# Statistics and up projections of a gated masked matmul as partial tiles of the PE array, with a fourth base tile in the first stage

### What does this kernel compute?

```python
def _layernorm(x, axis=-1, eps=1e-5):
    m = jnp.mean(x, axis=axis, keepdims=True)
    v = jnp.var(x, axis=axis, keepdims=True)
    return (x - m) / jnp.sqrt(v + eps)

# x [2, 8192, 4096]; weight, mask, W_base [4096, 4096]; lora_A [16, 8, 4096];
# lora_B [16, 4096, 8]; router_W [16, 4096]; active = 4 of 16 experts
xn = _layernorm(x)
block_mask = mask.reshape(nb, 32, kb, 32).astype(jnp.float32).sum(axis=(1, 3)) > 0
s = jnp.einsum('bsk,nk->bsn', xn, weight * elem_mask)     # elem_mask: block_mask repeated 32 x 32

y = jnp.einsum('bth,oh->bto', xn, W_base) + b_base
z = jnp.einsum('bth,erh->bter', xn, lora_A[active])
contribs = jnp.einsum('bter,eor->bteo', z, lora_B[active]) * 2.0
logits = (jnp.einsum('bth,eh->bte', xn, router_W) + router_b)[..., active]
alpha = softmax(jnp.log(domain_prior[active] + 1e-12) + logits, axis=-1)
g = silu(y + jnp.einsum('bteo,bte->bto', contribs, alpha))
out = x + s * g
```

### Which lines change?

A fourth base tile joins the first stage: its weights go, cast, into the upper two ring buffers (`wb3`), which the ring uses only after that tile's last base matmul, and its matmuls run one token block late. The statistics matmuls use 64 columns of the array each, even chunks in the lower half and odd ones in the upper half of one bank; the transposing matmul against `fold` adds the halves. The sums over squares go to the same halves. Row sums of the first four base tiles and the first four masked tiles come from 32 one-column matmuls each (`tile_sum`) and no longer from trees on VectorE. `dg` and the ones for the two broadcasts of each token block are bf16. LoRA rows of token block t sit in partitions 32t to 32t+31 of `zwd`, `lbp` holds all of B in each of the four row groups, and from the fifth tile on the four up projections, each on 32 rows of the array and each into its own bank, open the banks of a phase ahead of its chunks. The freed statistics bank joins the others, and `bank_plan` deals out seven banks. Masks and weights of the first stages are loaded in another order, and evacuations and mask work are interleaved anew.

The diff, cut:

```diff
 TPC = NT * TB
 NP = 16
-NU = 3
+NU = 4
+NI = 3
...
 def ring_positions():
 
-    n = {("rp",): 0}
+    n = {}
+    used = [0] * NR
+    order = [0, 1] * 4 + [0] + [2, 3, 1, 0] * (3 * NN)
 
     def put(*key):
-        n[key] = len(n)
+        s = order[len(n)]
+        n[key] = (s, used[s])
+        used[s] += 1
...
+    put("rp")
+    for i in range(NU):
+        masks(i)
+        weights(i)
...
-        if q == 1:
+        if q == 0:
             put("a")
-        if q == 3:
-            put("b")
-    for t in (1, 2, 3):
+    for j in range(NP):
+        put("x", 1, j)
+        if j == 0:
+            put("b", 0)
+        if j in (1, 3, 5, 7):
+            put("wb", 3, j // 2)
+    for t in (2, 3):
         for j in range(NP):
             put("x", t, j)
+    for q in (1, 2, 3):
+        put("b", q)
...
+def bank_plan():
...
+    place = {key: n for n, key in enumerate(evacs)}
+    free = [-7, -6, -5, -4, -3, -2, -1]
+    plan = {}
+    for key in starts:
+        b = free.index(min(free))
+        plan[key] = (b, max(free[b] + 1, 0), place[key])
+        free[b] = place[key]
+    return plan
...
+    wb3 = stage[:, 2048:4096].bitcast(BF16)
...
-        def room(n):
-            if n >= NR:
-                eng.wait_ge(ring_us[n % NR], n // NR)
+        def room(*key):
+            s, before = pos[key]
+            if before:
+                eng.wait_ge(ring_us[s], before)
+            elif s >= 2:
+                eng.wait_ge(y3_done, 1)
...
+        def y3_chunks(t, k0, k1):
+            for kc in range(k0, k1):
+                if kc == 0:
+                    bank_free(eng, "y", 3, t)
+                    if t == 0:
+                        eng.wait_ge(ws_d, NI)
+                if t == 0 and kc % 8 == 0:
+                    cast_done(eng, "wb", 3, kc // 8)
+                mm = eng.matmul(bank("y", 3, t)[:], wb3[:, kc * 128:(kc + 1) * 128],
+                                xq(t, kc), start=kc == 0, stop=False)
+            if k1 == NK and t == 3:
+                mm.then_inc(y3_done, 1)
...
+        def stat_group(t, g):
+
+            if g == 0 and t > 0:
+                eng.wait_ge(fin_d, NF * t)
+            for kc in range(8 * g, 8 * g + 8):
+                h = 64 * (kc % 2)
+                eng.matmul(misc[h:h + 64, :], lz[:, kc * LZC:kc * LZC + 64], xq(t, kc),
+                           start=kc < 2, stop=False, tile_position=(0, h))
 
         def sq_sum(t, g):
 
             n = 4 * t + g
+            h = 64 * (g % 2)
             eng.wait_ge(sa_d, 4 * n + 4)
-            eng.matmul(stat[:], lq, sqa[:, (n % 2) * TB:(n % 2 + 1) * TB], start=False, stop=g == 3
-                       ).then_inc(sq_mm, 1)
+            eng.matmul(misc[h:h + 64, :], lq[:, 0:64], sqa[g],
+                       start=False, stop=g >= 2, tile_position=(0, h)).then_inc(sq_mm, 1)
...
         def transposes(t):
             eng.wait_ge(fin_d, NF * t + 1)
             for c in range(4):
-                mm = eng.transpose(misc[:, c * 128:(c + 1) * 128], st[:, c * 128:(c + 1) * 128],
-                                   ident_f)
+                mm = eng.matmul(misc[:, c * 40:(c + 1) * 40], st[:, c * 128:(c + 1) * 128],
+                                fold, start=True, stop=True)
             mm.then_inc(tr_mm, 1)
 
         def bcast_mean(t):
             eng.wait_ge(fin_d, NF * t + 8)
-            eng.matmul(misc[:], ones_f, dg[:], start=True, stop=True).then_inc(bc_mm, 1)
+            eng.matmul(misc[:], ones_b, dg, start=True, stop=True).then_inc(bc_mm, 1)
 
         def bcast_rstd(t):
             eng.wait_ge(fin_d, NF * t + 11)
-            eng.matmul(misc[:], ones_f, dg[:], start=True, stop=True).then_inc(bc_mm, 1)
+            eng.matmul(misc[:], ones_b, dg, start=True, stop=True).then_inc(bc_mm, 1)
 
         def zw_rows(t):
             eng.wait_ge(fin_d, NF * t + 20)
             for c in range(4):
-                mm = eng.matmul(misc[0:32, c * 128:(c + 1) * 128], zwt[:, c * 32:(c + 1) * 32],
-                                ident_b, start=True, stop=True)
+                mm = eng.matmul(misc[32 * t:32 * t + 32, c * 128:(c + 1) * 128],
+                                zwt[:, c * 32:(c + 1) * 32], ident_b, start=True, stop=True,
+                                tile_position=(0, 32 * t))
             mm.then_inc(zt_mm, 1)
 
-        def lora_close(i, t):
-            if i >= 8 and i % 8 == 0 and t == 0:
-                eng.wait_ge(zmv_d, 2 * (i // 8))
-            mm = eng.matmul(pb[y_grp(i, t) % 6][:], lbp[:, (i % 8) * 128:(i % 8 + 1) * 128],
-                            zwd[:, col(t)], start=False, stop=True)
-            mm.then_inc(y_cl, 1)
+        def lora(i, t, start):
+            return eng.matmul(bank("y", i, t)[:], lbp[32 * t:32 * t + 32, i * 128:(i + 1) * 128],
+                              zwd[32 * t:32 * t + 32, :], start=start, stop=not start,
+                              tile_position=(32 * t, 0))
 
         def lora_start(t):
             eng.wait_ge(fin_d, NF * t + 21)
             if t == 0:
-                cast_done(eng, "b")
-            for i in range(NU):
-                lora_close(i, t)
+                cast_done(eng, "b", 0)
+            for i in range(NI):
+                lora(i, t, False).then_inc(y_cl, 1)
...
+        def tile_sum(dst, w, k0, k1, opens=True):
+
+            for kc in range(k0, k1):
+                mm = eng.matmul(dst, w[:, kc * 128:(kc + 1) * 128], ones_b[:, 0:1],
+                                start=opens and kc == 0, stop=kc == NK - 1,
+                                skip_group_check=not opens)
+            if k1 == NK:
+                mm.then_inc(ws_mm, 1)
...
         def y_group(i, t):
-            g = y_grp(i, t)
-            w = wbuf[phase_y(i) % 3]
+            w = y_tile(i)
             for kc in range(NK):
-                if kc == 0:
-                    eng.wait_ge(evac_d, g - 5)
                 if t == 0 and kc % 8 == 0:
                     ring_used("wb", i, kc // 8)
-                eng.matmul(pb[g % 6][:], w[:, kc * 128:(kc + 1) * 128], xq(t, kc),
-                           start=kc == 0, stop=False)
-            lora_close(i, t)
+                mm = eng.matmul(bank("y", i, t)[:], w[:, kc * 128:(kc + 1) * 128], xq(t, kc),
+                                start=False, stop=kc == NK - 1)
+            mm.then_inc(y_cl, 1)
...
         for j in range(NP):
             y_pair(0, j)
-            if j == 7:
+            if j % 4 == 0:
+                if j == 0:
+                    eng.wait_ge(init_c, 32)
+                for i in range(NI):
+                    tile_sum(pb[6][:, i:i + 1], y_tile(i), 2 * j, 2 * j + 8, opens=i == 0)
...
+            if j in (9, 11, 13):
+                stat_group(0, (j - 9) // 2)
+            if j in (9, 11):
+                sq_sum(0, (j - 9) // 2)
 
         for t in range(1, NT):
+            done = 0
             for j in range(NP):
                 if t == 1 and j == 0:
                     eng.wait_ge(lz_d, 9)
+                    eng.wait_ge(as_d, 1)
                 y_pair(t, j)
+                more = max(0, (j - 3) * NK // 12) if t == 1 else 2 * j + 2
+                if more > done:
+                    y3_chunks(t - 1, done, more)
+                    done = more
                 if j == 0:
+                    stat_group(t - 1, 3)
+                if j == 1:
+                    sq_sum(t - 1, 2)
+                    sq_sum(t - 1, 3)
+                if j == 2:
+                    transposes(t - 1)
+                if j == 4:
+                    bcast_mean(t - 1)
+                if j == 6:
+                    bcast_rstd(t - 1)
+                if j == 8:
+                    zw_rows(t - 1)
+                if j == 10:
+                    lora_start(t - 1)
                     if t == 1:
-                        for s in range(12, 16):
-                            stat_pair(0, s)
-                        sq_sum(0, 2)
-                    else:
-                        stat_pair(t - 1, 15)
-                    sq_sum(t - 1, 3)
-                if j == 1 and t == 1:
-                    eng.wait_ge(as_d, 1)
-                    for i in range(NU):
-                        wsum(i, whi0[:, i * 128:(i + 1) * 128], wlo0[:, i * 128:(i + 1) * 128],
-                             256 + i)
-                if j == 2:
+                        for q in (1, 2, 3):
+                            cast_done(eng, "wb", 3, q)
+                        tile_sum(misc[:, 256:257], wb3, 0, NK)
+                    if t == 3:
+                        mask_sum(0)
+                if j == 12:
                     if t == 1:
                         eng.wait_ge(ws_d, NU)
-                    else:
-                        eng.wait_ge(fin_d, NF * (t - 1))
-                    transposes(t - 1)
-                if 2 <= j:
-                    stat_pair(t, j - 2)
-                if j in (5, 9, 13):
-                    sq_sum(t, j // 4 - 1)
-                if j == 5:
-                    bcast_mean(t - 1)
-                if j == 7:
```

(221 more changed lines are left out.)

378 lines of the change are left out of this document (179 added, 199 removed).

### What did one profiled run look like?

The page is one execution under the profiler, slowest core; times in us unless marked ns, Lnnn a source line. Parts: engine busy times, 40 slices in busy tenths (PEclk is TensorE's granted clock), DMA queues, the critical chain, the costliest instruction groups (busy, mean ns, idle before and its releaser), DMA issues.

```text
span 1921.1 us, 27394 instructions; the slowest of 8 cores (1914.3 to 1921.1 us)
## 1 busy us (share of the span) xinstructions
PE 1861.6 (97%) x8708; PEld 842.9 (44%) x8708; DVE 1323.2 (69%) x2173; ACT 292.3 (15%) x330; POOL 392.3 (20%) x341
## 2 busy tenths in 40 slices
PE   4798999999999999999999999999999999999998
PEld 1343444444444444444444444444444444444443
DVE  3778788667676766766676666667677667667664
ACT  0564101111111111111111101111111111111110
POOL 3322213112211111121111112211112212111221
PEclk8899999999999999999999999999999999999999
DMA  9993465445554445555444554544455544445451
GB/s 148 163 199 85 127 181 185 141 153 161 159 157 149 131 139 153 163 154 160 149 131 139 158 165 154 154 148 133 137 165 159 160 153 139 136 143 165 154 153 33
DMA packets 102526, 284.98 MB, mean 148 GB/s; under 512 B 11632, under 2 KB 11888, under 8 KB 102384
## 3 DMA queue, kind: packets, MB, share of 16 engines
q1 hardware_dynamic: 53712, 195.32, 34.0%
q10 hardware_dynamic: 37440, 67.46, 10.7%
q0 software_dynamic: 11232, 20.45, 7.1%
HBM read 270.09 MB, written 33.55 MB: 158 GB/s over the span
## 4 chain that ended last, share of the span: by engine, by line
PE 91%; DVE 4%; DMA 2%; issue 2%; ACT 0%; DVEq 0%; POOL 0%; POOLq 0%; ACTq 0%; SPq 0%
PE pb L428 43%; PE pb L441 42%; PE pb L352 3%; DMA wbuf<-wbp 1%; PE pb L396 1%; PE pb L361 1%; DVE sb L573 1%; DVE sb L576 1%; DMA xn<-xa 0%; DMA ring<-wp 0%; DVE gbuf L666 0%; DVE gbuf L663 0%; DVE gbuf L769 0%; DVE pooled L623 0%; DVE sb L782 0%
## 5 line engine op out<-in xcount | busy, mean ns | idle before, releaser
L428 PE MATMUL pb<-xn,wbuf 128*128 128x512 bf16 x4096 | 892.7, 379 | 4.3 <-DVE wbuf L651 4.3
L441 PE MATMUL pb<-xn,wbuf 128*128 128x512 bf16 x3712 | 822.9, 380 | 0.0
L428 PEld LDWEIGHTS pb<-xn,wbuf 128*128 128x128 bf16 x4096 | 398.2, 98 | 482.2 <-issue 8.1
L441 PEld LDWEIGHTS pb<-xn,wbuf 128*128 128x128 bf16 x3712 | 361.5, 98 | 433.3 <-issue 3.9
L1083 POOL TENSOR_TENSOR xres<-xres,gbuf 128x512 f32<-128x512 f32 x128 | 190.9, 1492 | 775.8 <-DVE gbuf L787 766.7
L573 DVE TENSOR_TENSOR sb<-wbuf 128x512 f32<-128x512 bf16 x256 | 231.2, 903 | 171.3 <-ACT wbuf L989 112.7
L1077 POOL TENSOR_TENSOR gbuf<-gbuf,rbc 128x512 f32<-128x512 f32 x128 | 155.5, 1218 | 653.5 <-ACT gbuf L1011 653.5
L1011 ACT ACTIVATE gbuf<-gbuf,cf_sb 128x512 f32<-128x512 f32 x128 | 92.3, 722 | 873.0 <-DVE gbuf L773 827.8
L989 ACT CAST wbuf<-ring 128x1024 bf16<-128x1024 f32 x116 | 120.8, 1041 | 612.6 <-issue 525.6
L576 DVE TENSOR_TENSOR sb<-sb 128x256 f32<-128x256 f32 x256 | 160.3, 626 | 27.3 <-DVE sb L573 0.9
L651 DVE TENSOR_TENSOR wbuf<-ring,texp 128x1024 bf16<-128x1024 f32 x128 | 160.7, 1258 | 1.4 <-DMA ring<-wp 0.9
(11 more groups left out here) (100 smaller groups left out, 436.2 us busy)
## 6 DMA issues: line engine op xcount, KB each, us to landing
ring<-mkp SPq DMA_DIRECT2D x128, 512.0 KB, 4.2
ring<-wp SPq DMA_DIRECT2D x128, 512.0 KB, 4.6
ring<-wbp SPq DMA_DIRECT2D x116, 512.0 KB, 3.8
xres<-xa ACTq DMA_DIRECT2D x128, 256.0 KB, 3.1
out<-xres ACTq DMA_DIRECT2D x128, 256.0 KB, 2.2
xn<-xa POOLq DMA_DIRECT2D x64, 256.0 KB, 9.7
wbuf<-wbp POOLq DMA_DIRECT2D x12, 256.0 KB, 9.8
ring<-rp SPq DMA_DIRECT2D x1, 256.0 KB, 2.8
```

What stands on the lines that cost most here:

```text
L428: mm = eng.matmul(pb[g % 6][:], w[:, kc * 128:(kc + 1) * 128], xq(t, kc), start=kc == 0, stop=kc == NK - 1)
L441: eng.matmul(pb[g % 6][:], w[:, kc * 128:(kc + 1) * 128], xq(t, kc), start=kc == 0, stop=False)
```

### How long did it take before?

| | |
|---|---|
| time, median of 3 runs | 1922.58 us (1922.11 to 1923.23) |
| profiled execution's own time | 1922.65 us |
| its span, slowest core (all: 1914.3 to 1921.1) | 1921.1 us |
| PE busy | 1861.6 us (97%), 8708 matmuls |
| DVE busy | 1323.2 us (69%) |
| ACT, POOL busy | 292.3 us, 392.3 us |
| chain that ended last | PE 91%, DVE 4%, DMA 2%, issue 2% |
| granted TensorE clock, mean of the core | 0.989 |

### What did the forecast say?

The prediction took TensorE to bound the kernel from about 84 us on. Its terms, 16 + 15.5 + 5 + 16 - 5, about 47 us, gave 1875 us, range 1863 to 1893.

### What happened to the run time?

Run time went down by 1.7%.

The changed kernel takes 1890.53 us (median of 4 runs, 1890.17 to 1890.60 for three of them) against 1922.49 us before: a ratio of 0.9833, 95% interval 0.9813 to 0.9852. That is 32 us less, a clear gain, and 15.5 us short of the forecast's 1875 us. One execution of the four, at 1976.36 us, had one die at a granted clock of 0.945 to 0.948 and doesn't enter the ratio.

A forecast was written before the change was run, and what follows sets the result against it.

The forecast's parts named there:

- The term for waits: Before the fifth base tile: idle time after 84 us, slow clock and idle start, 16 us counted as recovered, an estimate.
- Up projections: Pairs from the fifth base tile on: four 32-row tiles side by side, about 0.28 us instead of 0.86; gain 16 us.
- No new wait from seven banks: Later phases: the banks the up projections need were emptied most of a phase earlier, so no new wait.
- Statistics in halves: First part, until 339.5 us: 128 statistics matmuls and 16 for squares pair up in halves, taking off 15.5 us.
- bf16 broadcasts: First part: eight broadcasts in bf16 instead of two-pass fp32 save 5 us.
- Tile sums: Eight sums of 32 one-column matmuls, some 0.03 us each, cost 1 us a tile, 5 us outside the idle start.
- the work of the fourth tile covers its loads: First stage: four more bf16 transfers into a saturated DMA are covered by the fourth base tile's work.

### Why was the prediction right in kind and 15 us short?

The main cause of the 32 us: TensorE bounds this kernel and the change gives it less to do for the same result. 12 us come from the four up projections of each later pair of phases running side by side on 32 rows each. With those projections put back over the full array, nothing else changed, the kernel took 1902.5 us, and a pair went from 55.84 to 56.28 us. The other 20 us on the slowest cores (21.6 us on the mean of the eight spans) were gained before the fifth base tile. By the sum of terms below, some 9 us of them are work that TensorE no longer has (statistics in halves and bf16 broadcasts, less what was added), and some 11 us are shorter waits and less time at the slow clock. TensorE's idle time before the fifth base tile went from 53.6 us to 45.2 us: its waits for VectorE fell from 23.2 to 10.3 us, and those for DMA grew from 30.4 to 34.8 us.

The time lies within the range that was forecast, 1863 to 1893 us, 2.5 us from its slow end. The kind of gain in each term was right, but several sizes were not. The term for waits, which was an estimate, is the one whose mechanism failed, since the change made two new waits.

Point by point, as forecast and as measured:

- Up projections, forecast 16 us, measured 12.0 us (28 x 0.43). The four take 0.33 us and the matmuls ahead of them 0.09 us longer, together 0.42 us in place of 0.86 us, and a pair is 0.43 us shorter in all; I had put 0.28 us. The Trainium skill, "TensorEngine Tiling (Array Packing)", Key Properties, says that changing the tiling mode drains the array. The 0.09 us agree with it.
- No new wait from seven banks: right, TensorE idled 0.05 us in the later 1563.7 us.
- Statistics in halves, forecast 15.5 us, worth 10.5 us of TensorE's time by the trace. Eight chunks cost 0.98 us and not 0.86 us, and two of the four sums over squares of a block stand alone and save nothing, which leaves 12.2 us; then the base matmuls ahead of each group in halves take 0.09 us longer, 19 times, 1.7 us. With the statistics over all columns again the kernel was 6.6 us slower than the changed one by its ratio, and 7 to 8 us by a run on the same chip; the remaining 1 to 3 us are open.
- bf16 broadcasts, forecast 5 us, and 5.2 us by the trace: eight at 0.21 us in place of 0.86 us.
- Costs left out: the transposing fp32 matmul against the folding matrix takes 0.81 us in place of 0.43 us, 1.5 us in four blocks; the first stage's projections use one row tile at a time, and with the matmuls ahead of them cost 0.4 us more in three of the token blocks and 0.2 us in the last, about 1.3 us.
- Tile sums: forecast 5 us outside the idle start, measured 4.0 us, five times 0.80 us. Thirty-two one-column matmuls at 25 ns each is little for taking a tree off VectorE. The Trainium skill, "TensorEngine Tiling (Array Packing)", Instruction Overhead, gives each matmul an overhead of about 60 cycles, so that one column takes as long as 60. That is 25 ns at 2.4 GHz, an estimate from the page's figure; the trace agrees with its 25 ns.
- Waits and slow clock, forecast 16 us recovered: the step that failed. What is left of the 20.0 us for them, when the terms above are taken off, is 20.0 - 10.5 - 5.2 + 1.5 + 1.3 + 4.0 = 11.1 us; 8.4 us of it show as less idle time. The gain I counted on was there: with one-column sums in place of VectorE's trees over the first three base tiles, nothing else changed, the kernel before dropped to 1912.3 us, 10 us less. But the change made two new waits. First, I wrote that the work of the fourth tile covers its loads in the saturated DMA. It doesn't: they stand in the queue in the second token block, ahead of x, and TensorE waits for x meanwhile, since that tile's matmuls start only in the fifth chunk pair. With these loads an eighth as large the waits for x behind the first arrival fell from a mean of 7.4 us to 2.7 us, and the kernel took 1885.8 us. The waits fell on every core; the 4.7 us in the time are less sure, as the two intervals overlap. Second, I did not look at the change in the order of the steps: the scaled LoRA rows are now asked for two chunk pairs earlier, and TensorE waited 3.3 and 4.4 us for them. With that step put back by two pairs, and the two steps behind it by one, the kernel took 1881.3 us.

So the shortfall of 15.5 us is, rounded, 4 in the projections, 5 in the statistics, 3 in costs left out less 1 for cheaper sums, and 5 in waits. These terms are read from one core of each kernel, and single cores reach the second token block several us apart, so each wait term is good to a few us. What the fourth base tile brings by itself was not tried. In the trace the first masked phase no longer has the two waits of 2 us (2.04 and 2.05 us) that it began with, though one of 2.2 us now stands at the second masked tile, and its loads cost about 5 us.

Why VectorE was late with the scaled LoRA rows is argued from the trace, not tried. ScalarE in the changed kernel (start, duration, what it waited for), around the square root of the second token block:

```profile
101.75 2.12 ACT L1095 ACTIVATE xres<-xn 128x1024 bf16<-128x1024 bf16 x2
115.78 1.28 ACT L1099 ACT_TABLE_LOAD   x1 [11.91 <-DVE var L800]
...
117.19 1.04 ACT L1095 ACTIVATE gbuf<-xn 128x1024 bf16<-128x1024 bf16 x1
118.13 1.04 ACT L1095 ACTIVATE xres<-xn 128x1024 bf16<-128x1024 bf16 x1
122.24 1.28 ACT L1103 ACT_TABLE_LOAD   x1 [3.07 <-DVE lbp L827]
...
123.66 1.04 ACT L1095 ACTIVATE xres<-xn 128x1024 bf16<-128x1024 bf16 x1
124.61 1.04 ACT L1095 ACTIVATE gbuf<-xn 128x1024 bf16<-128x1024 bf16 x1
125.55 1.99 ACT L1095 ACTIVATE xres<-xn 128x1024 bf16<-128x1024 bf16 x2
```

The square root now stands after the third of the next block's squares in ScalarE's program, where it stood after the fifth. ScalarE, which ran its instructions in the program's order, sat 11.9 us waiting for the variance, then 3.1 us for the logits, with a table load of 1.28 us each time. Over the four token blocks it waited 36.0 us for the variance, and 12.2 us in the kernel before. The squares behind, 1.04 us each, had to be caught up, and VectorE's step with the LoRA rows stands behind the seventh of them.

### What carries over to other kernels?

Where TensorE never idles, small matmuls that use a quarter or half of the array are worth packing, but price the pack from its edges: here half of the time was saved, not three quarters. Moving work that covers a wait into a stage moves its loads too; look at where they stand in a queue that is already full. And when a change reorders a chain of small steps, check each "asked for" against when the other engines can have it: the two new waits here were worth about 5 and 9 us when each was taken away alone; they were not taken away together. Such a wait is worth finding, as the statistics in halves brought no more than 7 to 8 us.

### What did the runs show of the hardware that was not expected?

- A wait costs more than its length. Granted clock before and behind the waits of 3.3 and 4.4 us (columns as above):

```profile
118.00:125.50 7.50, 7.50 (x36) 3.31 (x34) 3.67 (x11) 4.42 (x6) 2.11 (x4) 1.00 1.05 167
129.00:134.00 5.00, 4.98 (x18) 2.05 (x19) 3.36 (x8) 4.12 (x4) 1.97 (x4) 0.66 1.06 161
...
172.00:176.00 4.00, 4.00 (x16) 1.60 (x15) 3.73 (x6) 3.99 (x7) 2.51 (x2) 0.71 0.01 5
```

The granted clock is 1.00 before, and 0.66 and 0.71 in the stretches that begin as the waits end, so part of each was at 1.2 GHz and part at 2.4 GHz. Six base matmuls, which otherwise take 1.30 us up to the start of the next ones, took 1.99 and 2.40 us right behind the waits. With the LoRA rows asked for two chunk pairs later the kernel was 9 us faster, where the waits themselves shrank by 4.5 us on the slowest profiled core (7.7 to 3.2 us). On a chip on which both ran, the fifth base tile starts at 309.9 us on the mean of its eight cores, against 316.9 us in the kernel whose first stage differs from it in these steps alone: 7.0 us earlier, with 3.6 us less idle time.

- An fp32 matmul that moves 40 columns is recorded as two instructions, eight for the four, and costs 0.81 us, nearly twice the four fp32 transposes of 128 columns (0.43 us). Fewer moving columns did not make it cheaper. The two also differ in kind, a product and a transpose, and which of the two differences sets the price was not tried.

- Weights of 64 columns load no faster: the statistics' weight loads on the profiled core took 109 ns each by its records, and 99 ns when the same statistics used all 128 columns.
